# Three tile slots and a second pair of banks in the second projection of a quantized feed-forward layer, and its convolution's tail one chunk later

**Profile.** One profiled execution on the slowest core, in us unless ns is written; L12 is line 12 of the kernel. 1 busy time (PEld: TensorE's weight loads), 2 busy tenths in 40 slices (PEclk: granted clock), 3 DMA queues, 4 the chain that ended last, 5 costly groups with the idle time before them and its releaser, 6 DMA issues. The chain is left out here.

```text
span 5405.8 us, 35140 instructions; the slowest of 8 cores (5374.5 to 5405.8 us)
## 1 busy us (share of the span) xinstructions
PE 1837.8 (34%) x8500; PEld 906.8 (17%) x8500; DVE 3280.7 (61%) x4522; ACT 976.7 (18%) x1780; POOL 25.7 (0%) x52
## 2 busy tenths in 40 slices
PE   0065223056323033223222332223322310466566
PEld 0021111021111012111111111112211210122222
DVE  3223777322777777787778777788778777222222
ACT  2100122000212122222222222222222220000000
POOL 0000000000000000000000000000000000000000
PEclk9988666578666566656666666666666655788788
DMA  5512111212333310000000000000000003322322
GB/s 168 134 22 70 47 41 46 52 26 70 39 47 41 108 54 16 6 21 21 21 21 21 5 17 21 21 21 21 17 5 21 16 16 119 110 83 74 105 78 70
DMA packets 189265, 258.95 MB, mean 48 GB/s; under 512 B 63490, under 2 KB 131330, under 8 KB 187012
## 3 DMA queue, kind: packets, MB, share of 16 engines
q1 hardware_dynamic: 163716, 197.95, 13.8%
q10 hardware_dynamic: 18432, 41.97, 2.0%
q0 software_dynamic: 6912, 16.78, 2.0%
HBM read 188.47 MB, written 75.52 MB: 49 GB/s over the span
## 5 line engine op out<-in xcount | busy, mean ns | idle before, releaser
L846 PE MATMUL ps_a<-xqF,tw 128*128 128x258 bf16 (+1 forms) x2048 | 364.5, 337 | 1379.2 <-DVE ubuf L857 1171.2
L991 PE MATMUL ps_c<-tw,hq 128*128 128x512 bf16 x1024 | 418.4, 409 | 475.2 <-DMA hq<-hqs 397.9
L587 PE MATMUL ps_s<-kf,qf 128*128 128x512 bf16 x1024 | 293.5, 457 | 608.4 <-ACT disc L604 606.0
L870 ACT ACTIVATE vt<-ubuf,cbcol,cwcol 128x256 f32<-128x256 f32 x512 | 307.8, 601 | 954.3 <-DVE ubuf L857 952.2
L846 PEld LDWEIGHTS ps_a<-xqF,tw 128*128 128x128 bf16 x2048 | 222.2, 116 | 1516.6 <-issue 1456.3
L998 PE MATMUL ps_d<-tw,hq 128*128 128x512 bf16 x1024 | 416.5, 407 | 0.0
L846 PE MATMUL ps_b<-xqF,tw 128*128 128x258 bf16 (+1 forms) x2048 | 342.3, 322 | 109.9 <-DVE ubuf L857 108.7
L280 DVE TENSOR_SCALAR htile<-ps_c,f2cols 128x512 f32<-128x512 f32 x32 | 24.0, 751 | 558.1 <-PE ps_d L998 558.1
L794 DVE TENSOR_TENSOR accb<-accb,rbuf 128x2048 bf16<-128x2048 bf16 x256 | 313.5, 1225 | 19.7 <-issue 0.9
L741 DVE SCALAR_TENSOR_TENSOR vt<-ubuf,cwcol,vt 128x256 f32<-128x256 f32 x512 | 248.2, 485 | 84.3 <-issue 63.0
L755 ACT ACTIVATE ubuf<-vt 128x256 f32<-128x256 f32 x512 | 213.8, 418 | 332.9 <-DVE vt L747 332.9
(11 more groups left out here) (128 smaller groups left out, 2603.0 us busy)
## 6 DMA issues: line engine op xcount, KB each, us to landing
hqs<-hqst SPq DMA_DIRECT2D x16, 2048.0 KB, 8.8
wstage<-w1T SPq DMA_DIRECT2D x8, 2048.0 KB, 8.5
wstage<-w2T SPq DMA_DIRECT2D x32, 512.0 KB, 3.4
xres<-x_tm SPq DMA_DIRECT2D x32, 512.0 KB, 4.4
x1s<-x1t ACTq DMA_DIRECT2D x32, 512.0 KB, 8.8
qstage<-w1T SPq DMA_DIRECT2D x8, 2048.0 KB, 8.5
qstage<-w2T SPq DMA_DIRECT2D x32, 512.0 KB, 3.4
xres<-x1s SPq DMA_DIRECT2D x32, 512.0 KB, 5.8
```

The lines of the kernel that those rows point to most:

```text
L587: t.matmul(ps_s[kb][:, 0:KBW], qf[:, dc * S + qcol: dc * S + qcol + 128], kf[:, dc * S + kb * KBW: dc * S + (kb + 1) * KBW], start=(dc == ...
L846: lo=lo, hi=hi, w0=w0, W=W: t.matmul(bank[:, 0:W], tw[:, dc * H + hc * 128: dc * H + hc * 128 + 128], xqF[:, (par * DC + dc) * WW + (lo - w0):
L870: p.op("scalar", lambda sc, hc=hc, cpar=cpar: sc.activation(out=vt1[:, cpar * T1W2:cpar * T1W2 + T1], in_=ubuf[:, hc * T1W2 + 1:hc * T1W2 ...
L991: p.op("tensor", lambda t, qt=qt, hc=hc: t.matmul(ps_c[:, 0:DH], hq2[:, hc * T2 + qt * 128: hc * T2 + qt * 128 + 128], tw[:, hc * D + 0:hc ...
```

**Starting point.**

| | before |
|---|---|
| median of 3 runs | 5414.15 us (5408.11 to 5428.56) |
| profiled execution, its own time | 5407.32 us |
| its span, slowest core | 5405.8 us (cores 5374.5 to 5405.8) |
| busy: TensorE matmul, VectorE, ScalarE | 1837.8, 3280.7, 976.7 us |
| mean granted TensorE clock, slowest core | 0.690 of full |

**Computes.**

```python
h = bit_linear(x, w1)                       # [tokens, 4096]
h = depthwise_conv1d(h.transpose(0, 2, 1), conv_w, conv_b)
h = _silu(h.transpose(0, 2, 1))
x = _layernorm(x + bit_linear(h, w2), axis=-1)

def bit_linear(x, w):
    xq = act_quant(x)      # per token: round(x * 127 / max|x|), scaled back
    wq = weight_quant(w)   # -1, 0, 1 times a scale
    return jnp.einsum('bsd,hd->bsh', xq, wq)
```

**Modification.** In F1, vt1 has four slots instead of two, and the convolution's tail of chunk hc-2, not hc-1, is emitted after chunk hc. In F2 the loop goes over the 16 tiles of 256 tokens in one program block: hq2 has three slots of one tile, a slot is loaded again once the matmuls that read it are done, and the row blocks alternate between two pairs of banks (ps_c, ps_d and ps_s[0], ps_s[1]), so that a row block waits for the epilogue two before it.

```diff
--- before.py
+++ after.py
@@ -682,7 +682,7 @@
     WW = T1 + 32
     with nc.sbuf_tensor("xqF", [128, 2 * DC * WW], BF16) as xqF, \
          nc.sbuf_tensor("ubuf", [128, HC * T1W2], F32) as ubuf, \
-         nc.sbuf_tensor("vt1", [128, 2 * T1W2], F32) as vt1, \
+         nc.sbuf_tensor("vt1", [128, 4 * T1W2], F32) as vt1, \
          nc.sbuf_tensor("vt2", [128, 2 * T1W2], F32) as vt2, \
          nc.sbuf_tensor("maxM", [128, T1], F32) as maxM, \
          nc.sbuf_tensor("rbuf", [128, NQG * T1], BF16) as rbuf, \
@@ -736,25 +736,28 @@
             ld_cnt[i] = sem.n
 
         def emit_conv_tail(i, hc):
+            cq = hc % 4
             cpar = hc % 2
             p.wait("vector", ssm, ss_vt1[(i, hc)])
-            p.op("vector", lambda v, hc=hc, cpar=cpar: v.scalar_tensor_tensor(
+            p.op("vector", lambda v, hc=hc, cq=cq, cpar=cpar:
+                 v.scalar_tensor_tensor(
                 out=vt2[:, cpar * T1W2:cpar * T1W2 + T1],
                 in0=ubuf[:, hc * T1W2:hc * T1W2 + T1],
                 scalar=cwcol[:, 3 * hc:3 * hc + 1],
-                in1=vt1[:, cpar * T1W2:cpar * T1W2 + T1],
+                in1=vt1[:, cq * T1W2:cq * T1W2 + T1],
                 op0=ALU.mult, op1=ALU.add))
-            p.op("vector", lambda v, hc=hc, cpar=cpar: v.scalar_tensor_tensor(
-                out=vt1[:, cpar * T1W2:cpar * T1W2 + T1],
+            p.op("vector", lambda v, hc=hc, cq=cq, cpar=cpar:
+                 v.scalar_tensor_tensor(
+                out=vt1[:, cq * T1W2:cq * T1W2 + T1],
                 in0=ubuf[:, hc * T1W2 + 2:hc * T1W2 + 2 + T1],
                 scalar=cwcol[:, 3 * hc + 2:3 * hc + 3],
                 in1=vt2[:, cpar * T1W2:cpar * T1W2 + T1],
                 op0=ALU.mult, op1=ALU.add), inc=vv)
             ev_conv[(i, hc)] = vv.n
             p.wait("scalar", vv, ev_conv[(i, hc)])
-            p.op("scalar", lambda sc, hc=hc, cpar=cpar: sc.activation(
+            p.op("scalar", lambda sc, hc=hc, cq=cq: sc.activation(
                 out=ubuf[:, hc * T1W2 + 1:hc * T1W2 + 1 + T1],
-                in_=vt1[:, cpar * T1W2:cpar * T1W2 + T1], func=AF.Silu),
+                in_=vt1[:, cq * T1W2:cq * T1W2 + T1], func=AF.Silu),
                 inc=ssm)
             ss_silu[(i, hc)] = ssm.n
 
@@ -867,15 +870,16 @@
                     p.op("vector", lambda v, hc=hc: v.memset(
                         ubuf[:, hc * T1W2 + off + W:hc * T1W2 + T1W2], 0.0))
                 p.wait("scalar", vv, ev_u[(i, hc)])
-                p.op("scalar", lambda sc, hc=hc, cpar=cpar: sc.activation(
-                    out=vt1[:, cpar * T1W2:cpar * T1W2 + T1],
+                p.op("scalar", lambda sc, hc=hc: sc.activation(
+                    out=vt1[:, (hc % 4) * T1W2:(hc % 4) * T1W2 + T1],
                     in_=ubuf[:, hc * T1W2 + 1:hc * T1W2 + 1 + T1],
                     func=AF.Identity,
                     scale=cwcol[:, 3 * hc + 1:3 * hc + 2],
                     bias=cbcol[:, hc:hc + 1]), inc=ssm)
                 ss_vt1[(i, hc)] = ssm.n
-                if hc >= 1:
-                    emit_conv_tail(i, hc - 1)
+                if hc >= 2:
+                    emit_conv_tail(i, hc - 2)
+            emit_conv_tail(i, HC - 2)
             emit_conv_tail(i, HC - 1)
             if i >= 1:
                 emit_store(i - 1)
@@ -944,9 +948,9 @@
 
     quantize_weights(w2T, HC, D, 1)
 
-    NSB2 = T2 // 128
-    NHL = T2 // T1
-    with nc.sbuf_tensor("hq2", [128, HC * T2], BF16) as hq2, \
+    NSB1F = T1 // 128
+    NHQS = 3
+    with nc.sbuf_tensor("hq2", [128, NHQS * HC * T1], BF16) as hq2, \
          nc.sbuf_tensor("xres2", [128, 2 * D], F32) as xres2, \
          nc.sbuf_tensor("htile2", [128, D], F32) as htile2, \
          nc.sbuf_tensor("atile2", [128, D], F32) as atile2, \
@@ -957,57 +961,81 @@
          nc.sbuf_tensor("iqt2b", [128, D], I32) as iqt2b, \
          nc.sbuf_tensor("xqt2", [128, 2 * D], BF16) as xqt2:
         eb2 = (xres2, htile2, atile2, ln1t2, sqsc2, x1t2, iqt2, iqt2b, xqt2)
-        f1_dO, f1_dOb = dO.n, dOb.n
-        for j in range(NT2):
-            p = PB(nc, f"F2_{j}")
-            p.wait("sync", dS, dS.n)
-            if j == 0:
-                p.wait("sync", dO, f1_dO)
-                p.wait("sync", dOb, f1_dOb)
-            for hlf in range(NHL):
-                ti = j * NHL + hlf
-                p.op("sync", lambda s, ti=ti, hlf=hlf: s.dma_start(
-                    out=_ap(hq2, hlf * T1, [[HC * T2, 128], [T2, HC], [1, T1]]),
-                    in_=_ap(hqs.tensor, ti * HC * 128 * T1,
-                            [[T1, 128], [128 * T1, HC], [1, T1]])),
-                    inc=dS, k=16)
-            ld_hq = dS.n
-            dO_bases2 = {0: dO.n, 1: dOb.n}
-            ev_h1_list = []
-            for qt in range(NSB2):
-                row0 = j * T2 + qt * 128
-                ldsem = dX if qt % 2 == 0 else dXb
-                if qt >= 2:
-                    p.wait("sync", vv, ev_h1_list[qt - 2])
-                p.op("sync", lambda s, row0=row0, qt=qt: s.dma_start(
-                    out=xres2[:, (qt % 2) * D:(qt % 2 + 1) * D],
+        p = PB(nc, "F2")
+        p.wait("sync", dS, dS.n)
+        p.wait("sync", dSb, dSb.n)
+        p.wait("sync", dO, dO.n)
+        p.wait("sync", dOb, dOb.n)
+        p.wait("sync", dX, dX.n)
+        p.wait("sync", dXb, dXb.n)
+        hq_ld = {}
+        mm_after_f2 = {}
+        st_cnt2 = {}
+        dO_bases2 = {0: dO.n, 1: dOb.n}
+        ev_h1_list = []
+
+        def load_hq(i):
+            if i >= NHQS:
+                p.wait("sync", mm, mm_after_f2[i - NHQS])
+            sem = dS if i % 2 == 0 else dSb
+            p.wait("sync", sem, sem.n)
+            p.op("sync", lambda s, i=i: s.dma_start(
+                out=_ap(hq2, (i % NHQS) * HC * T1,
+                        [[NHQS * HC * T1, 128], [T1, HC], [1, T1]]),
+                in_=_ap(hqs.tensor, i * HC * 128 * T1,
+                        [[T1, 128], [128 * T1, HC], [1, T1]])), inc=sem, k=16)
+            hq_ld[i] = (sem, sem.n)
+
+        for i in range(min(NHQS, NT1)):
+            load_hq(i)
+        for i in range(NT1):
+            slot = (i % NHQS) * HC * T1
+            for sq in range(NSB1F):
+                st = i * NSB1F + sq
+                row0 = i * T1 + sq * 128
+                ldsem = dX if st % 2 == 0 else dXb
+                if st >= 2:
+                    p.wait("sync", vv, ev_h1_list[st - 2])
+                p.op("sync", lambda s, row0=row0, st=st: s.dma_start(
+                    out=xres2[:, (st % 2) * D:(st % 2 + 1) * D],
                     in_=x1s[row0:row0 + 128, :]), inc=ldsem, k=16)
-                if qt == 0:
-                    p.wait("tensor", dS, ld_hq)
-                if qt > 0:
-                    p.wait("tensor", vv, ev_h1_list[qt - 1])
+                if sq == 0:
+                    sem, cnt = hq_ld[i]
+                    p.wait("tensor", sem, cnt)
+                if st >= 2:
+                    p.wait("tensor", vv, ev_h1_list[st - 2])
+                banks = (ps_c, ps_d) if st % 2 == 0 else (ps_s[0], ps_s[1])
                 for hc in range(HC):
                     last = (hc == HC - 1)
-                    p.op("tensor", lambda t, qt=qt, hc=hc: t.matmul(
-                        ps_c[:, 0:DH],
-                        hq2[:, hc * T2 + qt * 128: hc * T2 + qt * 128 + 128],
+                    p.op("tensor", lambda t, slot=slot, sq=sq, hc=hc,
+                         banks=banks: t.matmul(
+                        banks[0][:, 0:DH],
+                        hq2[:, slot + hc * T1 + sq * 128:
+                            slot + hc * T1 + sq * 128 + 128],
                         tw[:, hc * D + 0:hc * D + DH],
                         start=(hc == 0), stop=(hc == HC - 1)),
                         inc=(mm if (last and NDH == 1) else None))
                     if NDH > 1:
-                        p.op("tensor", lambda t, qt=qt, hc=hc: t.matmul(
-                            ps_d[:, 0:DH],
-                            hq2[:, hc * T2 + qt * 128: hc * T2 + qt * 128 + 128],
+                        p.op("tensor", lambda t, slot=slot, sq=sq, hc=hc,
+                             banks=banks: t.matmul(
+                            banks[1][:, 0:DH],
+                            hq2[:, slot + hc * T1 + sq * 128:
+                                slot + hc * T1 + sq * 128 + 128],
                             tw[:, hc * D + DH:hc * D + 2 * DH],
                             start=(hc == 0), stop=(hc == HC - 1)),
                             inc=(mm if last else None))
-                par = qt % 2
+                par = st % 2
                 sto = dO if par == 0 else dOb
-                dep = dO_bases2[par] + (16 * (qt // 2) if qt >= 2 else 0)
-                ev = emit_epilogue(p, row0, ps_c, ps_d, mm.n, eb2, "ffn",
-                                   par, dep_store=dep, sto=sto, ldsem=ldsem)
+                dep = st_cnt2.get(st - 2, dO_bases2[par])
```

(9 more changed lines are left out.)

**Estimate beforehand.** TensorE was taken to set the pace in the second projection. From 5414 us, 264 for waits, 43 for clock and 6 for a smaller first load come off, 11 for the later tail is added: 5112 us, range 5070 to 5175.

**After the run.** New time over old: 0.945, so faster.

The changed kernel takes 5119.44 us (median of 8 runs, 5113.77 to 5142.79) against 5418.45 us for the kernel before (8 runs beside it): a ratio of 0.945, 95% interval 0.943 to 0.947. The profiled execution took 5113.77 us; the span of its slowest core is 5112.1 us (cores 5087.4 to 5112.1).

The account below looks back on a forecast made before the run.

Parts of the forecast that it names:

- Load waits: Second projection: with three tile slots, TensorE's seven block-start waits for hq, 26.8 us each, go; 187 us less.
- Bank waits: Second projection: with two pairs of banks, TensorE's 24 waits for the epilogue go, 77.3 us; epilogue near 7 us fits under 14.
- Clock: Second projection: without gaps TensorE's clock stays at 1.0, 14 to 14.4 us per row block instead of 15.5; 35 to 50 us less.
- The rival: Second projection: TensorE, fed without pause, gets half its clock; stage 893 us, kernel near 5540 us; "a small chance".
- The convolution's tail: First projection: the later tail brings nothing and may cost 0.7 us at each of 16 tile starts, 11 us.
- The other half of that step: First projection: the later tail brings nothing, since VectorE finds vt1 ready, 0.16 us idle ahead of it or none.

**Why the prediction was right, and where its sizes were off.**

The forecast was 5112 us with a range of 5070 to 5175; measured were 5119 us against 5418, a ratio of 0.945. The main cause is that TensorE no longer stands still in the second projection, and that its clock no longer falls there: on the slowest core that stage went from 789.3 to 466.6 us, by 322.7 us, on the average of the eight cores by 309 us, and the changed first projection gave 18.3 us back.

**Load waits.** The forecast took off seven waits of 26.8 us, 187 us, because a tile's load runs beside the matmuls of the tiles before it. This held: after the first, TensorE waits for no load. In a run with the three tile slots in one program block but one pair of banks the load waits were gone as well, and the stage was 184.1 us shorter than before, the kernel 5233 us. What the forecast had wrong here is what such a wait consists of: it took the 27 us for the time of a block's loads. In the first gap between two blocks of the trace before, TensorE ends at 4706.3, the last epilogue runs until 4713.3, the load is issued only at 4714.2, and the first matmul follows at 4733.6:

```profile
4712.45 0.81 DVE L322 TENSOR_SCALAR x1t<-atile,cols 128x1024 f32<-128x1024 f32 x1 [0.74 <-ACT cols L315]
...
4714.22 7.74 SPq L969 DMA_DIRECT2D hq<-hqs  x2
...
4733.61 0.59 PE L991 MATMUL ps_c<-tw,hq 128*128 128x512 bf16 x1 [27.33 <-DMA hq<-hqs]
```

So about 19 us pass from the issue of the loads to the first matmul, and the 8 us before are the epilogue and the end of the program block. Both parts went with the change, so the sum was not hurt; which of them needed the third slot and which the single program block, no run separates.

**Bank waits.** The forecast took off another 77 us, 24 waits for an epilogue to read the only pair of banks. This held too: no such wait is left. With the two pairs of banks alone, loads as before, the stage was 110.5 us shorter and the kernel took 5305 us. The epilogue fits as forecast: about 7 us of every 13.81 us go to it. The two waits shared a pattern that can be read from the profile before: the same gap, 27 us per block and 3.2 us per row block, on the engine that should have been busy. The Trainium skill's "Perfetto Trace Analysis", section Optimization Strategy, says that such consistent bubbles can mean that there is too little SBUF or PSUM for the next tile; this case's traces agree: the 27 us ended with more tile slots in one program block, the 3.2 us with more banks.

**Clock.** The forecast said that without gaps the granted clock would stay at 1.0, worth 35 to 50 us. That is right on the average of the cores, 40 us, and just above the range on the slowest core, 51 us; a row block takes 13.81 us where 14 to 14.4 had been assumed. The time in which TensorE is busy in the second projection, in us, shows what the falls of the clock cost, since the matmuls are the same in every row:

| second projection | slowest core | eight cores, about |
|---|---|---|
| as before | 496.5 | 484 |
| three tile slots, one pair of banks: 31 bank gaps | 484.1 | 482 |
| loads as before, two pairs of banks: 7 load gaps after the first | 459.9 | 460 |
| both changes: no gap after the first | 445.1 | 444 |

With bank gaps only, 39 us of matmul time were still lost, about 1.3 us for each of 31 gaps; with load gaps only 15 us, about 2.1 us for each of seven. So a long gap costs more clock than a short one, but the short ones cost more in all, because there are more of them. This is also part of why the two parts together bring more than the sum of each alone, 322.7 us against 184.1 + 110.5 on the slowest cores and 309 against 169 + 102 on the average: with the slots alone seven waits for banks appear that the load waits had covered, 22 to 23 us, and on the average most of the rest, 14 us, is clock. The two parts were run once each; their stage took 601 to 608 us and 667 to 679 us over the eight cores.

**The rival** in the forecast, half the clock under an unbroken load, did not come about: over 350 us without a gap the granted clock was 1.00.

**The convolution's tail.** The forecast said that the later tail brings nothing and costs about 11 us, since the third chunk of a tile comes before TensorE has delivered it. The mechanism was right, the term too small: VectorE waited 1.20 us at the tile start shown, where 0.7 had been estimated, and the stage grew by 18.3 us over 16 tiles, 1.14 us each. Over the whole stage its waits for TensorE ahead of the ubufs grew from 38.6 to 57.1 us. The change in the first projection alone had the same longer stage, 2470.8 us against 2452.5. With a third bank for that stage's chunks, tail and slots left as changed, the wait was gone, these waits were down to 31.1 us, the stage was back at 2451.4 us, and the kernel took 5094.9 us, a ratio of 0.939. The other half of that step held nearly: before, VectorE waited for vt1 only 4.4 us in all, 16 waits of at most 0.5 us, so there was little to gain; with the change these waits are gone.

**The sum.** On the slowest cores' traces 322.7 us less and 18.3 us more make 304 us; the traces differ by 293.7, because the unchanged stages ahead ended 10.6 us later in one trace than in the other, which is within what the cores of one run differ by. The medians differ by 299 us. That the forecast of 302 us came so close is partly luck. On the slowest core 8 us too little for the clock cancel 7 us too little for the first projection. On the average core the clock was sized about right, and the terms sum to 291 us, 11 less than forecast; how far the slowest core lies from the average was not part of the forecast.

**What to carry to other kernels.**

When the engine that sets a stage's pace shows the same gap over and over, count the gaps by what ends them, and expect that removing both kinds can bring more than the sum of each alone; matmul time between the gaps falls too if the granted clock in those windows is below 1.0. Split a wait for a load at the moment the load is issued: what lies ahead of it is not the load's time. Read all cores before sizing a term from the slowest one. Before moving work later in a stream to cover a wait, look at whether the wait is there, and at what the moved work was covering: here 1.04 us of tail had hidden TensorE's work on the third chunk. A bank more for the producer undid the loss.

**What the hardware showed that was not expected.**

A gap of 3.2 us between matmuls was enough to lose the upper level of the clock in some row blocks and not in others: with the three slots and one pair of banks, four row blocks in a row were granted 0.91, 1.00, 0.89 and 0.91 on average, 15.3 to 15.5 us of matmuls in place of 13.84. The mean of such a window mixes two levels, 0.50 and 1.00 (1.2 and 2.4 GHz). The Trainium skill's "TensorE: Matmul & The Clock Gate", section What's actually happening, knows the same two, the lower for an idle array and the upper for a busy one, and these windows agree with it.

Over the whole of that stage about two row blocks of three lost the upper level: the epilogues of the slowest core start 18.6, 17.2 and 18.9 us apart, over and over. In the kernel before, the cores met the same gaps differently: on the slowest core 6 of the 24 row blocks behind a bank gap ran at 1.00, on core 2 16 of 24. This is most of why the stage took 789 us on the one and 764 us on the other (496.5 and 477.8 us of matmuls); the traces do not show what decides it.

Dense matmuls on all eight cores kept the upper level: on the slowest core 1623 matmuls in 350 us, 215.7 ns each, with 149 GB/s of loads and stores beside them, and on every core the granted clock of these 350 us was 1.00. Residual tiles (xres) landed later with those loads beside them (median 7.4 us in place of 5.8), and seven epilogues waited for one; since TensorE needs the banks again only a row block later, no wait of TensorE followed.
